# Second attention of a perceiver layer: the softmax exponential moved forward in ScalarE's order

**Profile.** One profiled execution on the slowest core, in us unless ns is written; L12 is line 12 of the kernel. 1 busy time (PEld: TensorE's weight loads), 2 busy tenths in 40 slices (PEclk: granted clock), 3 DMA queues, 4 the chain that ended last, 5 costly groups with the idle time before them and its releaser, 6 DMA issues. The chain is left out here.

```text
span 482.0 us, 13886 instructions
## 1 busy us (share of the span) xinstructions
PE 419.0 (87%) x4037; PEld 338.6 (70%) x4037; DVE 321.8 (67%) x954; ACT 296.9 (62%) x875; POOL 206.8 (43%) x482
## 2 busy tenths in 40 slices
PE   0889999999999999999977898978979999989950
PEld 0567776777777776777755686777878888888850
DVE  5378888888888888888875478797571333333325
ACT  3588888888888888888876677753122332232234
POOL 0545545555554555555431010000005777777740
PEclk9999999999999999999999899999778999999995
DMA  5345111111111111111000000001007666666526
GB/s 159 75 155 195 42 36 33 44 33 44 33 44 33 37 39 33 44 33 44 0 2 1 0 2 0 2 1 65 24 1 228 217 215 212 196 204 208 193 57 243
DMA packets 31999, 38.86 MB, mean 81 GB/s; under 512 B 5952, under 2 KB 29184, under 8 KB 31712
## 3 DMA queue, kind: packets, MB, share of 16 engines
q1 hardware_dynamic: 29472, 33.35, 22.4%
q0 software_dynamic: 2496, 5.12, 3.6%
HBM read 33.80 MB, written 4.65 MB: 80 GB/s over the span
## 5 line engine op out<-in xcount | busy, mean ns | idle before, releaser
L398 ACT ACTIVATE PR<-PS,nmax 128x257 f32<-128x257 f32 x256 | 118.2, 475 | 30.3 <-DVE nmax L584 30.3
L584 DVE TENSOR_REDUCE nmax<-PS 128x1 f32<-128x257 f32 x256 | 90.5, 416 | 20.2 <-PE PS L859 20.1
L866 PE MATMUL PS<-I,PR 128*128 128x128 f32 x512 | 66.4, 273 | 0.0
L348 POOL DMA_INDIRECT XG<-x_table,IDX x39 | 37.9, 972 | 58.3 <-DVE IDX L787 46.7
L866 PEld LDWEIGHTS PS<-I,PR 128*128 128x128 f32 x512 | 57.9, 141 | 0.3 <-issue 0.3
L302 POOL TENSOR_TENSOR O<-OM 128x64 f32<-128x64 f32 x64 | 20.5, 321 | 82.5 <-DVE OM L607 82.5
L793 DVE TENSOR_TENSOR H<-PS,SG 128x384 f32<-128x384 f32 x39 | 21.7, 557 | 49.6 <-PE PS L1079 48.5
L398 ACT ACTIVATION_READ_ACCUMULATOR PR<-PS,nmax 128x1 f32 x256 | 52.0, 203 | 0.0
L527 ACT ACTIVATE SG<-PS 128x384 f32<-128x384 f32 x39 | 19.2, 491 | 49.4 <-PE PS L1079 48.0
L881 PE MATMUL PS<-PT,KV 128*32 128x128 f32 x1024 | 41.2, 278 | 6.6 <-DVE PT L589 6.6
L859 PE MATMUL PS<-KV,QM 32*128 32x257 f32 x512 | 45.8, 427 | 1.3 <-ACT PR L398 0.7
(11 more groups left out here) (194 smaller groups left out, 840.4 us busy)
## 6 DMA issues: line engine op xcount, KB each, us to landing
CR<-ctxT SPq DMA_DIRECT2D x64, 128.0 KB, 2.1
GC<-w_gate SPq DMA_DIRECT2D x39, 192.0 KB, 3.1
UC<-w_up SPq DMA_DIRECT2D x39, 192.0 KB
Y<-y_table SPq DMA_DIRECT2D x4, 512.0 KB, 5.0
DW<-w_down SPq DMA_DIRECT2D x1, 1536.0 KB, 6.0
NAMES<-lanes SPq DMA_DIRECT2D x1, 1344.0 KB, 9.9
X<-x SPq DMA_DIRECT2D x4, 256.0 KB, 3.8
x_table<-xe SPq DMA_DIRECT2D x4, 256.0 KB, 2.4
```

Source lines behind the costliest of these rows:

```text
L348: g.indirect_dma_start(XG[:, s % XRING, :], None, x_table[:, :], bass.IndirectOffsetOnAxis(IDX[:, s:s + 1], 0)).then_inc(gathered[s % XRIN ...
L398: a.activation(PR[:, j % 2, gr, 0:S], src, ACT.Exp, bias=bias, accum_out=rsum[:, j % 2, gr:gr + 1]).then_inc(exped, 1)
L584: v.tensor_reduce(nmax[:, gr:gr + 1], bank[gr][:, 0:S], AX.X, ALU.max, negate=True).then_inc(max_ready, 1)
L866: ins = t.transpose(bank[4 + ch][:, 128 * gr:128 * gr + 128], PR[:, j % 2, gr, KC * ch:KC * ch + KC], I128[:, :])
```

**Starting point.**

- median of 3 runs: 487.35 us (485.22 to 488.62)
- the profiled execution: its own time / its span: 483.88 us / 482.0 us
- busy over the span: PE, weight load, DVE, ACT, GpSimd: 87%, 70%, 67%, 62%, 43%
- granted TensorE clock, mean of the span: 0.964
- one turn of the loop, from one copy `XT<-PS` at 288.79 us to the same copy of the next turn at 297.49 us: 8.70 us
- PE's transposes of the probabilities (L975) waiting for ACT's exponential (L473), from 298 to 370 us: 5.0 us in 5 waits, longest 1.2 us
- each of the two small activations of the inverse deviation (L221, L223): 0.20 us

**Computes.**

```python
x = x + xattn(ctx, ctx, layernorm(x), ...)
x = x + attn(layernorm(x), ...)          # the part that the change touches
x = x + ffn(layernorm(x), ...)
...
query_r = pope((c_q @ W_qr), angles_q)   # softplus, then a rotation
key_r = pope(x @ W_kr, angles_k)
scores = (q_c . k_c + q_r . key_r) * (D_HEAD + D_ROPE) ** -0.5
attn = softmax(scores)
out = attn @ v @ W_out
```

**Change tried.** In ACT's program of the second attention, `softmax_exp(n)` goes from the start of turn n+1 to the place right behind `turned_keys(n + 1)` of turn n. The second half of the queries, `turned_queries(n + 1, 1)`, goes behind `normed_turned(n + 3)`. Nothing else is changed; all instructions and waits are the same, only ACT's order differs.

```diff
             for n in range(-3, PAIRS + 1):
                 if 0 <= n - 1:
-                    softmax_exp(n - 1)
                     probs_turned(n - 1)
                 if n == 0:
                     root_inverse(a, AT_2B, 2, EARLY, T)
...
                 if 0 <= n + 1 < PAIRS:
                     turned_queries(n + 1, 0)
                     turned_keys(n + 1)
-                    turned_queries(n + 1, 1)
+                if 0 <= n < PAIRS:
+                    softmax_exp(n)
                 if n + 3 < PAIRS:
                     normed_turned(n + 3)
+                if 0 <= n + 1 < PAIRS:
+                    turned_queries(n + 1, 1)
                 if n == PAIRS - 1:
                     root_inverse(a, AT_3, 3, 0, LATE)
```

**Forecast.** The prediction took PE as the second attention's fullest engine, pausing 1.19 us for the exponential in each 8.70 us turn. Its terms, 3.0 + 0.2 + 0.5 - 0.4 = 3.3 us less, gave 484.1 us, range 481.8 to 486.4.

**Effect.** Run time went down by 1.1%.

The kernel after the change took 480.64 us (median of 6 runs, 479.50 to 482.18), the kernel before on the same chip 486.74 us (6 runs, 485.22 to 488.62). The ratio is 0.9889, 95% interval 0.9857 to 0.9922. That is 5.4 us less, between 3.8 and 7.0; the medians themselves lie 6.1 us apart. The profiled executions took 479.78 us after and 483.88 us before, spans 477.9 and 482.0 us.

What follows compares the result with a forecast made beforehand.

Steps and rivals of the forecast that it cites:

- The main cause: Second attention: the exponential, run right behind the copy of keys, releases PE earlier, which alone would take 1.1 us from a turn.
- The cap of 0.6 us a turn: Projections in five turns: they come forward only about 0.6 us, then wait for VectorE's softplus step reading their banks.
- The loss at the end: End of the loop: inverse deviations of 12 tiles, behind the last exponential, hold up VectorE's normalising by about 0.4 us.
- the sum over the turns: Whole loop: 3.0 us from five turns, 0.2 and 0.5 from two others, minus 0.4 at the end: 3.3 us less.
- its term for the last two: Last two turns: the one without projections, bound by VectorE, gives perhaps 0.2 us; the last gives back its 0.54 us.
- The strongest way to the other side: Most turns: centred scores come after the copy of keys, ScalarE stands still, the clock falls a little in routing: about 489 us.

**Why the prediction was right in its direction and wrong in its size.**

**The main cause is the one forecast: the exponential no longer stands behind the copies for the next pair, and TensorE no longer waits for it.** TensorE's pause ahead of the transposes of the probabilities fell from 1.19 to 0.15 us, a middle turn of the loop (from one scores' maximum to the next) from 8.70 to 8.11 us. With the exponential forward alone the turns 2 to 5 were the same 8.10 to 8.11 us and the kernel took 481.6 us (ratio 0.990, interval 0.985 to 0.995); with the second half of the queries put behind the copy of the normed rows and the exponential left in its old place, the turn rose to 8.99 us and the time to 490.4 us.

**The cap of 0.6 us a turn was right.** The forecast said that 1.1 us could be freed, but the projections would then wait for VectorE's softplus step, which reads the banks they write. The weight load of the projections did come 0.07 us after that step. With VectorE's residual and statistics moved behind the softplus step the turn fell further, to 7.66 us. That is 1.04 us under the 8.70 of before, as much as TensorE's pause had shrunk by: the cap is shown, not only argued.

**The loss at the end was forecast as 0.4 us and is 0.27 us.** The inverse deviations behind the last exponential hold up VectorE's normalising; with that exponential put back, the delay was gone in the trace, though the time (481.40 us) cannot show so little. The forecast's own figures gave 0.3 and not 0.4: the exponential's end at 331.40 us and two activations of 0.20 make 331.80, and the normalising had begun at 331.51.

**The step that failed is the sum over the turns, above all its term for the last two.** Forecast: 3.0 us for five turns, 0.2 for turn 6, 0.5 for turn 7, minus 0.4, in all 3.3 us. Measured by the traces, with turn 1 of before taken where its clock was full: 0.85 (turn 1) + 2.4 (turns 2 to 5) + 0.35 + 0.98 - 0.27 = 4.3 us. The whole stretch from the first scores' maximum to the routing, in the second traces of both kernels, was 4.24 us shorter. Two terms were mis-sized by more than 0.2 us:

- Turn 1 won 0.85 us, not 0.6. VectorE has no residual to add there yet, so its softplus step is early: in the first lines below, of the changed kernel, it ended at 272.27 us, before TensorE even turned the probabilities at 272.92. The cap does not bind, and the whole difference of the pause (0.15 us against 0.99) came through.
- The last two turns won 1.33 us, not 0.74. I took what each turn can win from the slack that the trace of before shows in that turn: VectorE's 0.18 us in turn 6, TensorE's pause of 0.54 us in turn 7. But in turn 6 TensorE's transposes came 0.77 us earlier (2.39 instead of 3.16 us after the scores' maximum began), VectorE could take up 0.35, and the lead that was left was collected in turn 7, where TensorE's transposes began 2.23 us after the maximum instead of 3.15 (319.94 - 317.71 against 325.04 - 321.89). The lead left over, 0.77 - 0.35 = 0.42 us, and the pause of 0.54 make 0.96 of the 0.98 us that turn 7 won. This is read off the traces, which agree in it; no run tests the lead by itself.

The start of turn 1, first in the changed kernel, then in the kernel before (its second trace shows the same 0.99 us):

```profile
271.52 0.75 DVE L655 SCALAR_TENSOR_TENSOR SPL<-PS,LG 128x576 f32<-128x576 f32 x1
...
272.92 0.66 PE L977 MATMUL PS<-I,SE 128*128 128x128 f32 x4 [0.15 <-ACT SE L473]
```

```profile
272.70 0.91 PE L975 MATMUL PS<-I,SE 128*128 128x128 f32 x4 [0.99 <-ACT SE L473]
```

Turn 6, which lies between the two maxima `nm<-PS`, before and after the change:

```profile
314.44 0.69 DVE L679 TENSOR_REDUCE nm<-PS 128x16 f32<-128x512 f32 x1
...
317.60 0.66 PE L975 MATMUL PS<-I,SE 128*128 128x128 f32 x4 [1.21 <-ACT SE L473]
...
320.15 0.26 DVE L668 RECIPROCAL inv<-PS 128x16 f32<-128x16 f32 x1 [0.18 <-PE PS L984]
...
321.89 0.69 DVE L679 TENSOR_REDUCE nm<-PS 128x16 f32<-128x512 f32 x1
```

```profile
310.61 0.69 DVE L681 TENSOR_REDUCE nm<-PS 128x16 f32<-128x512 f32 x1
...
313.00 0.66 PE L977 MATMUL PS<-I,SE 128*128 128x128 f32 x4 [0.44 <-ACT SE L473]
...
317.71 0.65 DVE L681 TENSOR_REDUCE nm<-PS 128x16 f32<-128x512 f32 x1
```

**The larger part of the miss is the base and scatter, not the mechanism.** The forecast of 484.1 us was taken off a median of 487.35 us in 3 runs of the kernel before; its later medians, each of 16 or 17 runs, were 485.98 and, on another chip, 485.62. With 4.3 us off those one gets 481.3 to 481.7, and the changed kernel took 480.64 us in 6 runs and, on that other chip, 480.99 in 12. So of the 3.4 us between forecast and result the sum made 1.0, the base 1.4 to 1.7, and the remaining 0.7 to 1.0 cannot be told from scatter. The first ratio (0.9889) puts the gain at 5.4 us, the second, from the other chip (0.9910, interval 0.9877 to 0.9944), at 4.4; 4.3 us lies in both intervals, and 3.3 us, a ratio of 0.9932, lies outside the first and inside the second. The two ratios also fall on either side of the line of 1% that the chances (0.16 for more, 0.79 for less) were given for. Whether the change also spares the clock, by up to about 1 us in the mean, stays open.

**The strongest way to the other side did not happen.** It needed the centred scores to come later than the copy of keys, so that ScalarE stands still. In a middle turn they were ready 0.27 us before that copy ended (at 295.81 against 296.08 us); only for the seventh pair they came later, by 0.11 us (at 319.08 against 318.97 us).

**What to carry to other kernels.**

On an in-order engine, put the work that another engine is standing for ahead of the copies that nobody awaits yet, and look which wait takes over: here 1.04 us of a pause went and 0.59 came out as time, because the bank was still being read elsewhere. In a software pipeline, don't cap each turn's gain by the slack that the old trace shows in that turn alone. A lead that one engine wins in a turn bound by another can be carried on and paid out later, as the traces of the last two turns suggest here. Before explaining a difference of one turn between two traces, look at the granted clock in it and compare the turns that repeat.

**What the runs showed of the hardware.**

TensorE's granted clock has two levels here, 2.4 and 1.2 GHz (the figure of a stretch of 4 us is a mean; most stand at 1.00, those inside the longest falls at 0.50), and where it falls to the lower one changes from one execution of a program to the next. In the first trace of the kernel before, eight projections at the fall took 3.58 us and 2.11 us in the later turns, and the turn took 1.67 us longer than in the second trace; the second trace lost its time earlier instead, and reached the first scores 2.96 us later (272.09 against 269.13 us), with spans of 482.9 and 482.0 us in the end. In the first trace of the changed kernel the 24 routing products took 3.76 us at a clock of 0.75 (332 to 336 us), against 2.74 us at full clock before. Such shifts are of the size of the effect studied here.

The Trainium skill, "TensorE: Matmul & The Clock Gate", Part 1 (The HAM clock gate), says that the window in which TensorE's activity is watched is free-running and does not restart with the kernel, and that the number of slow matmuls at a kernel's start differs from run to run for that reason. It says this of the start of a kernel. The two traces of the kernel before would fit the same reading in the middle of one (a fall at 272 us in one, at 248 and 264 us in the other), but no run here shows the reason.
